# Third layer's routing: places by counted thresholds in token order, scatters added to the residual

## The chip, the cores and the metric

One Trainium2 chip, one NeuronCore of it. The kernel runs eight stages (four layers, each an attention and a feed-forward) in one launch. The metric is the device time of the whole launch in microseconds.

## The reference

The part that matters is the feed-forward of the third layer: mixture-of-attention routing. x has 2 batches, 1024 tokens, 256 features. For each batch and each of 4 gates, 256 tokens are chosen as queries and 128 as keys, attend, and are scattered back.

```python
def _L2_ffn_ref(x, w_qr, w_kvr, w_q, w_kv, w_out, null_kv, null_token):
    NQ, NK, H, DH = (256, 128, 8, 64)
    q_logits = jnp.einsum('bnd,gd->bgn', x, w_qr)
    q_top, q_idx = jax.lax.top_k(q_logits, NQ)
    kv_logits = jnp.einsum('bnd,gd->bgn', x, w_kvr)
    kv_top, kv_idx = jax.lax.top_k(kv_logits, NK)
    ...                                  # attention over the chosen tokens
    o = jnp.einsum('bgne,gde->bgnd', o, w_out) * jax.nn.sigmoid(q_top)[..., None]
    summed = jnp.zeros_like(x).at[b2, flat_idx].add(flat_o)
    counts = jnp.zeros((b, n), x.dtype).at[b2, flat_idx].add(1.0)[..., None]
    return jnp.where(counts > 0, summed / jnp.clip(counts, 1e-05), null_token)

x = x + jnp.tanh(g_ffn[2]) * _L2_ffn_ref(_layernorm(x, axis=-1), ...)
x = x + jnp.tanh(g_xattn[3]) * _L3_xattn_ref(_layernorm(x, axis=-1), ctx_1024, ctx_1024)
```

## The kernel before

Each stage is one or more blocks. In a block every engine has its own instruction stream, the streams meet through semaphores, and a barrier of all engines closes the block. Tokens lie in 16 tiles of 128 partitions; `c.x` is the residual by token, `c.xn` the normalised copy by token, `c.xnT` the same by feature. The order of work is the order in which the code is written; nothing plans it.

`layer2_routed` has three parts.

1. **Routing** (lines 2584 to 2647). TensorE makes the logits of 16 rows (2 batches x 4 gates x queries and keys) by 1024 tokens, one row to a partition. VectorE then finds the largest 256 of every row in 32 rounds of `max` (the eight largest, line 2629) and `match_replace` (line 2631 strikes them out). After 16 rounds the struck ones are the 128 of the key rows. Five steps (lines 2637 to 2646) turn the marks into each token's place in its list, `pos` (row layout). TensorE transposes places and sigmoids into token layout (line 2608), ScalarE copies them out (lines 2619, 2620) as `posT` and `sigT`.
2. **The pairs** (lines 2684 to 2937). For each of 8 pairs (batch, gate): TensorE gathers the chosen tokens by one-hot matmuls, makes keys, values and queries, attends (helpers at lines 392 to 502) in two halves of 128 queries, and scatters the result by one-hot matmuls (line 2763) into PSUM. VectorE builds one-hots (`choose`, `lay_back`), takes maxima, normalises (`att_normalise`, lines 477 and 483), splits the projected output into two parts (`finish`, lines 2907 and 2909) and, in `send_back` (lines 2888, 2890), adds the scattered rows, times the sigmoid, into an accumulator that lies in `xnT`. GpSimd copies the last key's column.
3. **Mean, residual, normalisation** (`mean` at line 2944 and `norm_and_turn` at line 206). A block of its own. For each of 16 tiles VectorE divides by the count, adds the null token where the count is 0, adds the gated result to the residual and takes statistics; then ScalarE takes the square root of the variances, VectorE inverts and centres, TensorE transposes (line 267) and ScalarE copies out (line 256). SyncE loads the last layer's weights (`load_l3f`) meanwhile.

The fourth layer's attention follows (lines 3010 on).

## Time and profile before

| | us |
|---|---|
| median of 3 runs | 2459.62 |
| lowest and highest | 2454.72, 2461.33 |
| the profiled execution, its own time | 2460.48 |
| its span, first to last instruction | 2458.6 |
| TensorE busy | 1931.2 (79%) |
| VectorE busy | 1247.7 (51%) |
| ScalarE busy | 786.1 (32%) |
| GpSimd busy | 362.2 (15%) |

PE is TensorE's matmuls, PEld its weight loads, DVE VectorE, ACT ScalarE, POOL GpSimd, SP SyncE. Times inside the span count from its first instruction. PEclk is the granted TensorE clock as a share of 2.4 GHz, so 0.50 is 1.2 GHz. An f32 matmul of the source appears as two instructions; a transpose, or a bf16 matmul, as one. A row "128x512 f32<-..." gives partitions and elements to a partition. In a timeline the bracket at the end is the idle time of that engine before the instruction, and who ended it.

### The profile page before, as it was taken

The page shows a single profiled execution, that of the slowest core. Times are in us where ns is not written, and L with a number is a line of the kernel's source. Part 1 is how long each engine was busy: PE and PEld are TensorE (multiplying, and loading weights), DVE is VectorE, ACT ScalarE, POOL GpSimd, SP SyncE. Part 2 cuts the span into 40 slices and gives each one's busy share as a digit, 9 for nine tenths or more (in the row PEclk, how much of TensorE's full clock was granted, in tenths as well). Part 3 has the DMA queues.
Part 4 walks back from the last instruction along what each step waited for, and adds up shares of the span by engine and source line. Part 5 has one row for each costly group of instructions (what it writes and reads, how often), then busy time and mean ns, then how long its engine had stood idle before and what let it go on. Part 6 is the DMA issues. An engine that isn't in the chain of part 4 may idle for free. (4 is left out here: it accounts for less than half of the span.)

```text
span 2458.6 us, 34324 instructions
## 1 busy us (share of the span) xinstructions
PE 1931.2 (79%) x12064; PEld 1423.9 (58%) x12064; DVE 1247.7 (51%) x2371; ACT 786.1 (32%) x1879; POOL 362.2 (15%) x569
## 2 busy tenths in 40 slices
PE   4699699976999975099989997699971079999376
PEld 2477455543333434099989995688860068888352
DVE  5887322225677744022222224677756835444668
ACT  2366011102333324023323322466630023233155
POOL 0222011110111012611111114011220000000024
PEclk9799699988999987599999999899996579999687
DMA  2100100000000020388787872100000012121101
GB/s 85 65 2 2 39 0 0 0 0 5 0 1 1 0 84 0 140 319 309 296 345 277 305 303 63 48 1 2 1 1 1 0 65 86 44 86 41 36 1 35
DMA packets 48165, 189.82 MB, mean 77 GB/s; under 512 B 5811, under 2 KB 31771, under 8 KB 36908
## 3 DMA queue, kind: packets, MB, share of 16 engines
q0 software_dynamic: 14304, 131.08, 14.1%
q1 hardware_dynamic: 33748, 57.23, 6.7%
q8 instruction: 71, 1.16, 0.2%
q14 instruction: 42, 0.34, 0.0%
HBM read 171.72 MB, written 16.58 MB: 77 GB/s over the span
## 5 line engine op out<-in xcount | busy, mean ns | idle before, releaser
L2126 PEld LDWEIGHTS bank<-weights_b,expert_weights 128*128 128x128 f32 x2496 | 328.4, 194 | 16.7 <-issue 1.7
L2126 PE MATMUL bank<-weights_b,expert_weights 128*128 128x128 f32 x2496 | 333.5, 277 | 1.1 <-ACT weights_b L2157 1.1
L2186 DVE TENSOR_TENSOR weights_b<-weights_b,bank 128x128 f32<-128x128 f32 x312 | 89.7, 288 | 349.5 <-ACT weights_b L2168 348.2
L2168 ACT ACTIVATE weights_b<-bank 128x128 f32<-128x128 f32 x312 | 86.6, 278 | 295.5 <-PE bank L2126 292.2
L1149 PE MATMUL bank<-xn_feat,weights_b 128*128 x320 | 148.3, 607 | 4.1 <-DVEq L1283 4.1
L2136 PE MATMUL bank<-xn_feat,weights_b 128*128 128x256 f32 x416 | 126.6, 386 | 6.7 <-DVE weights_b L2186 6.5
L1173 DVE TENSOR_TENSOR hidden<-silu,bank 128x512 f32<-128x512 f32 x40 | 27.5, 688 | 159.4 <-ACT silu L1167 158.4
L1149 PEld LDWEIGHTS bank<-xn_feat,weights_b 128*128 128x128 f32 x320 | 62.4, 196 | 67.3 <-issue 65.1
L2468 ACT ACTIVATE p_l<-p_l,least_l 128x154 f32<-128x154 f32 x256 | 82.1, 410 | 56.2 <-DVE least_l L2507 56.2
L1416 PE MATMUL bank<-xn_feat,weights_a 128*128 128x512 f32 x192 | 92.4, 604 | 5.7 <-DVE slot_attn L1538 5.7
L1167 ACT ACTIVATE silu<-bank 128x512 f32<-128x512 f32 x40 | 23.9, 598 | 211.9 <-PE bank L1151 174.6
L1950 POOL DMA_INDIRECT expert_weights<-in_L_gate_up,expert_rows x39 | 36.9, 947 | 359.3 <-PE bank L2126 326.4
L1159 PE MATMUL bank<-weights_b,hidden 128*128 128x256 f32 x320 | 82.0, 404 | 8.7 <-DVE hidden L1177 8.7
L2608 PE MATMUL bank<-ident,place_rows 16*128 16x16 f32 x8 | 1.0, 265 | 107.2 <-DVE place_rows L2646 107.2
L267 PE MATMUL bank<-ident,xn_tok 128*128 128x128 f32 x96 | 17.5, 367 | 79.8 <-DVE xn_tok L244 79.8
L2498 DVE TENSOR_TENSOR p_l<-bank,normed_again_then_keys 128x462 f32<-128x462 f32 (+1 forms) x96 | 50.0, 578 | 56.6 <-PE bank L2383 56.6
L1159 PEld LDWEIGHTS bank<-weights_b,hidden 128*128 128x128 f32 x320 | 60.4, 197 | 27.1 <-issue 19.4
L2136 PEld LDWEIGHTS bank<-xn_feat,weights_b 128*128 128x128 f32 x416 | 63.4, 193 | 10.8 <-issue 10.8
L2061 PE MATMUL bank<-ident,weights_b 128*128 128x128 f32 x78 | 15.4, 281 | 68.6 <-DMA weights_b<-sorted_x 68.6
L1416 PEld LDWEIGHTS bank<-xn_feat,weights_a 128*128 128x128 f32 x192 | 36.5, 193 | 53.9 <-issue 47.4
L2935 POOL COPY pl_r<-weights_a 128x8 f32<-128x8 f32 x16 | 3.1, 192 | 428.2 <-ACT weights_a L421 428.2
L2136 PE MATMUL bank<-weights_b 128*128 128x256 f32 x208 | 64.1, 390 | 2.1 <-DVE weights_b L2186 0.3
(495 smaller groups left out, 4229.3 us busy)
## 6 DMA issues: line engine op xcount, KB each, us to landing
weights_b<-in_L_gates SPq DMA_DIRECT2D x8, 2048.0 KB, 7.8
sorted_x<-weights_b SPq DMA_DIRECT2D x1, 4992.0 KB, 16.5
weights_b<-sorted_x SPq DMA_DIRECT2D x39, 128.0 KB, 8.4
sorted_y<-weights_b SPq DMA_DIRECT2D x39, 128.0 KB, 8.0
weights_a<-place_rows_wide SPq DMA_DIRECT2D x8, 512.0 KB
x_tok<-in_x SPq DMA_DIRECT2D x1, 2048.0 KB
out_x<-x_tok SPq DMA_DIRECT2D x8, 256.0 KB, 2.1
consts<-in_consts SPq DMA_DIRECT2D x1, 1344.0 KB
```

Of the source, the lines that this page charges most:

```text
L1149: mm = pe.matmul(c.banks[bank[p]][:, :], w(k), rhs(k), start=(k == 0), stop=(k == KD - 1))
L1159: mm = pe.matmul(c.banks[banks[tt // 2]][:, tt % 2 * D:(tt % 2 + 1) * D], hT[:, tt * P:(tt + 1) * P], wd, start=first and tt % 2 == 0, sto ...
L1167: act.activation(sg[:, p, :], c.banks[GATE[p]][:, :], ACT.Silu).then_inc(s["silu_done"], 1)
L1173: ins = dve.tensor_tensor(hT[:, p, :], sg[:, p, :], c.banks[UP[p]][:, :], ALU.mult)
L1416: pe.matmul(c.banks[bank][:, :], whh[:, k, cols[i]], sl(k, n), start=(k == 0), stop=False)
L1950: pool.indirect_dma_start(wexp[:, q % RING, :], None, c.dram["L1_gate_up"], bass.IndirectOffsetOnAxis(ap=erow[:, q:q + 1], axis=0)).then_i ...
L2126: mm = pe.matmul(c.banks[m % 4][:, j * SG:(j + 1) * SG], w[:, o:o + P], xsT[:, p, k, :], start=(k == 0), stop=(k == KD - 1), skip_group_ch ...
L2136: pe.matmul(c.banks[YB_[p]][:, 0:D], hT[:, m % 4, :], wdown[p][:, m * D:(m + 1) * D], start=(m == 0), stop=(m == EB - 1)).then_inc(s["down ...
L2168: act.activation(sg[:, m % 4, :], c.banks[m % 4][:, 0:SG], ACT.Silu).then_inc(s["silu_done"], 1)
L2186: dve.tensor_tensor(hT[:, m % 4, :], sg[:, m % 4, :], c.banks[m % 4][:, SG:2 * SG], ALU.mult).then_inc(s["h_ready"], 1)
L2468: e = act.activation(v, v, ACT.Exp, bias=least[:, t % 2, n:n + 1])
L2498: dve.tensor_tensor(heads(p[:, t % RING, :, :], e, js), score_bank(t, g, e)[:, 0:len(js) * M].rearrange("p (j n) -> p j n", n=M), mb[:, t ...
```

## The change

**Routing.** Logits are made in token layout (128 tokens on partitions, 16 rows along the free axis, 8 tiles): 32 source matmuls of 8 columns each. The threshold of every row, its k-th largest value, is found by a search over the bits of a float: in each of 11 rounds VectorE compares all 128 x 8 x 16 logits with 8 candidates for each row (two instructions of 128x512, f32 in, bf16 out), TensorE adds the marks over all tokens by a matmul with ones (8 bf16 matmuls of 128 columns, after one of a single row that sets the sum to minus the wanted count), and VectorE keeps the largest candidate whose count is enough. A first count of the logits that are at least 0 says which rows have a negative threshold; for those the signs are turned. Then the places: marks for above and equal, a scan along the tiles, a matmul with a strictly lower triangle for the tokens before within a tile, ties in token order, eight small steps, and transposes of `posT` into the row layout `pos`, which is needed for the store to memory. A table of 400 KB of constants is loaded.

**Pairs.** The gate, the mean and the sigmoid are folded into one factor for every token and row (`shares`, after the second maxima of pair 0), `send_back` adds straight into `c.x`, the null token is added in pairs 0 and 1 (`add_null`, 8 instructions each, after `finish`), and batch 0 gets its statistics in pair 4 (`norm_first`) and is centred in pair 5 (`centre_first`); GpSimd takes the inverse root in between. In the last pair the statistics of batch 1 follow each sum.

**After the pairs.** The block of means is gone. What is left: aggregates of 8 tiles, root on GpSimd in two halves, 8 centrings, 32 transposes of which the first 16 wait for nothing, 8 copies by ScalarE, and the load of the last weights.

The core of the diff (indentation shortened):

```diff
+W = RADIX * NR
+tab = c.sb(prep, "select_table", [P, 2 * NR + 4 * W + 2 * ST_ * NR])
+kvec, turned_k, digits = tab[:, 0:NR], tab[:, NR:2 * NR], tab[:, 2 * NR:2 * NR + W]
+powers = [tab[:, 2 * NR + n * W:2 * NR + (n + 1) * W] for n in (1, 2, 3)]
+inside = tab[:, 2 * NR + 4 * W:2 * NR + 4 * W + 2 * ST_ * NR]
...
+        sp.dma_start(tab[:, :], c.dram["L2_select"]).then_inc(s["tab_loaded"], 16)
...
+        for t in range(ST_):
+            for b in range(B):
+                for k in range(KD):
+                    mm = pe.matmul(c.banks[0][:, t * NR + b * 2 * GATES:t * NR + (b + 1) * 2 * GATES],
+                                   c.xnT[:, k, b * S + t * P:b * S + (t + 1) * P],
+                                   wr[:, k, b, b * 2 * GATES:(b + 1) * 2 * GATES],
+                                   start=(k == 0), stop=(k == KD - 1), skip_group_check=True)
+        mm.then_inc(s["logits"], 1)
+        pe.wait_ge(s["ones_ready"], 1)
+        pe.wait_ge(s["compared"], 1)
+        for t in range(ST_):
+            mm = pe.matmul(c.banks[CB][:, 0:NR], ones[:, :], cmp[:, t, 0:NR], start=(t == 0), stop=(t == ST_ - 1))
+        mm.then_inc(s["zero_counted"], 1)
+        for n in range(rounds):
+            for half in range(2):
+                pe.wait_ge(s["compared"], 2 + 2 * n + half)
+                if half == 0:
+                    pe.matmul(c.banks[CB][:, 0:W], c.ones[0:1, :], less[:, :], start=True, stop=False)
+                for t in range(half * ST_ // 2, (half + 1) * ST_ // 2):
+                    mm = pe.matmul(c.banks[CB][:, 0:W], ones[:, :], cmp[:, t, :], start=False, stop=(t == ST_ - 1))
+            mm.then_inc(s["counted"], 1)
...
+        pe.wait_ge(s["ahead_ready"], 1)
+        n_ = 2 * NR * ST_
+        pe.matmul(c.banks[PB][:, 0:n_], before[:, :], ind[:, :], start=True, stop=False)
+        pe.matmul(c.banks[PB][:, 0:n_], ones[:, :], ahead[:, :], start=False, stop=True)
+        pe.matmul(c.banks[CB][:, 0:NR], ones[:, :], by_row(cum[:, 0:NR * ST_])[:, :, ST_ - 1], start=True,
+                  stop=True).then_inc(s["placed"], 1)
+        pe.wait_ge(s["pos_ready"], 1)
...
+        act.wait_ge(s["logits"], 1)
+        of = c.banks[0][:, 0:ST_ * NR].rearrange("p (t n) -> p t n", n=NR)
+        act.activation(lg[:, :, :], of, ACT.Copy).then_inc(s["evac"], 1)
+        act.activation(sigT[:, :, :], of, ACT.Sigmoid)
+        act.wait_ge(s["turned"], 1)
+        act.activation(pos[:, 0:CH], c.banks[3][0:NR, :], ACT.Copy)
...
-        for stage in range(2):
-            with dve.Fori(0, NKV // 8) as i:
-                n = stage * (NKV // 8) + i
-                dve.max(best[:, :], lg[:, :]).then_inc(s["best_ready"], 1)
-                held(dve, s["best_ready"], n + 1, s["gate_dve"])
-                dve.match_replace(lg[:, :], best[:, :], lg[:, :], PICKED).then_inc(s["replaced"], 1)
-                held(dve, s["replaced"], n + 1, s["gate_dve"])
-            if stage == 0:
-                dve.tensor_scalar(early[:, :], lg[:, :], PICKED, None, ALU.is_equal).then_inc(s["step"], 1)
...
+        steps = [0]
+        def step(ins):
+            steps[0] += 1
+            ins.then_inc(s["step"], 1)
+            dve.wait_ge(s["step"], steps[0])
+        def wide(v):
+            return v.unsqueeze(1).broadcast_to([P, RADIX, NR])
+        def per_token(v):
+            return v.unsqueeze(1).broadcast_to([P, ST_, NR])
+        def compare(of):
+            h = ST_ // 2
+            for half in range(2):
+                ts = slice(half * h, (half + 1) * h)
+                dve.tensor_tensor(cmp[:, ts, :].rearrange("p t (d r) -> p t d r", d=RADIX),
+                                  mag[:, ts, :].unsqueeze(2).broadcast_to([P, h, RADIX, NR]),
+                                  by_digit(of).unsqueeze(1).broadcast_to([P, h, RADIX, NR]),
+                                  ALU.is_ge).then_inc(s["compared"], 1)
+        def keep(n, of):
+            dve.wait_ge(s["counted"], n + 1)
+            step(dve.scalar_tensor_tensor(out=held_[:, :], in0=c.banks[CB][:, 0:W], scalar=0.0, in1=of,
+                                          op0=ALU.is_ge, op1=ALU.mult))
+            step(dve.tensor_reduce(low, held_[:, :].rearrange("p (d r) -> p r d", d=RADIX), AX.X, ALU.max))
+        dve.wait_ge(s["evac"], 1)
+        dve.tensor_scalar(cmp[:, :, 0:NR], lg[:, :, :], 0.0, None, ALU.is_ge).then_inc(s["compared"], 1)
+        dve.wait_ge(s["tab_loaded"], 16)
+        dve.wait_ge(s["zero_counted"], 1)
+        step(dve.tensor_tensor(neg, c.banks[CB][:, 0:NR], kvec, ALU.is_lt))
+        step(dve.tensor_scalar(sgn, neg, -2.0, 1.0, ALU.mult, ALU.add))
+        step(dve.tensor_tensor(mag[:, :, :], lg[:, :, :], per_token(sgn), ALU.mult))
+        step(dve.tensor_tensor(kk, neg, turned_k, ALU.mult))
+        step(dve.tensor_tensor(kk, kk, kvec, ALU.add))
+        step(dve.tensor_scalar(by_digit(less[:, :]), kk[0:1, :].unsqueeze(1).broadcast_to([1, RADIX, NR]), -1.0, None, ALU.mult))
+        for n in range(3):
+            of = powers[0]
+            if n:
+                of = cand[:, :]
+                step(dve.tensor_tensor(by_digit(of), by_digit(powers[n]), wide(low), ALU.mult))
+            if n == 2:
+                step(dve.tensor_scalar(of, of, FLT_MAX, None, ALU.min))
+            compare(of)
+            keep(n, of)
+        step(dve.tensor_tensor(by_digit(base[:, :]), by_digit(digits), wide(low), ALU.mult))
+        for n in range(3, rounds):
+            finer = 2.0 ** -min(3 * (n - 2), 23)
+            step(dve.scalar_tensor_tensor(out=by_digit(cand[:, :]), in0=by_digit(base[:, :]), scalar=finer, in1=wide(low),
+                                          op0=ALU.mult, op1=ALU.add))
+            compare(cand[:, :])
+            keep(n, cand[:, :])
+        step(dve.tensor_tensor(low, low, sgn, ALU.mult))
+        n_ = NR * ST_
+        over, same = by_row(ind[:, 0:n_]), by_row(ind[:, n_:2 * n_])
+        for to, op in ((over, ALU.is_gt), (same, ALU.is_equal)):
+            step(dve.tensor_tensor(to.rearrange("p r t -> p t r"), lg[:, :, :], per_token(low), op))
+        step(dve.tensor_tensor_scan(cum[:, :], inside, ind[:, :], 0.0, ALU.mult, ALU.add))
+        dve.tensor_tensor(ahead[:, :], cum[:, :], ind[:, :], ALU.subtract).then_inc(s["ahead_ready"], 1)
+        dve.wait_ge(s["placed"], 1)
+        step(dve.tensor_tensor(need, kvec, c.banks[CB][:, 0:NR], ALU.subtract))
+        wanted = need.unsqueeze(2).broadcast_to([P, NR, ST_])
+        over_at, same_at = by_row(c.banks[PB][:, 0:n_]), by_row(c.banks[PB][:, n_:2 * n_])
+        step(dve.tensor_tensor(few[:, 0, :, :], same_at, wanted, ALU.min))
+        step(dve.tensor_tensor(few[:, 1, :, :], same_at, wanted, ALU.is_lt))
+        step(dve.tensor_tensor(few[:, 0, :, :], few[:, 0, :, :], over_at, ALU.add))
+        step(dve.tensor_tensor(few[:, 1, :, :], few[:, 1, :, :], same, ALU.mult))
+        step(dve.tensor_tensor(few[:, 1, :, :], few[:, 1, :, :], over, ALU.add))
+        step(dve.scalar_tensor_tensor(out=few[:, 2, :, :], in0=few[:, 0, :, :], scalar=1.0, in1=few[:, 1, :, :],
+                                      op0=ALU.add, op1=ALU.mult))
+        dve.tensor_scalar(posT[:, :, :].rearrange("p t r -> p r t"), few[:, 2, :, :], -1.0, None,
+                          ALU.add).then_inc(s["pos_ready"], 1)
+        dve.wait_ge(s["turned"], 2)
+        dve.tensor_copy(pos[:, CH:S], c.banks[4][0:NR, :])
...
+    def shares():
+        for b in range(B):
+            dve.tensor_scalar(msk[:, b, :, :], posT[:, :, b * 2 * GATES:b * 2 * GATES + GATES], 0.0, None,
+                              ALU.is_ge).then_inc(s["step"], 1)
...
+        dve.wait_ge(s["step"], 8)
+        for b in range(B):
+            q = slice(b * 2 * GATES, b * 2 * GATES + GATES)
+            dve.tensor_tensor(share[:, :, q], sigT[:, :, q], part[:, b * ST_:(b + 1) * ST_].unsqueeze(2).broadcast_to(
+                [P, ST_, GATES]), ALU.mult).then_inc(s["shared"], 1)
+    def add_null(b):
+        for t in range(b * ST_, (b + 1) * ST_):
+            dve.scalar_tensor_tensor(out=tok(c.x, t), in0=nul[:, :], scalar=fill[:, t:t + 1], in1=tok(c.x, t),
+                                     op0=ALU.mult, op1=ALU.add).then_inc(s["nulled"], 1)
+    def statistics(t):
+        dve.bn_stats(c.stats[:, t, 0:6], tok(c.x, t)).then_inc(s["stat"], 1)
     def send_back(i):
         for f in range(ST_ // 2):
             dve.wait_ge(s["scattered"], 4 * i + f + 1)
-            if i % GATES and f == 0:
-                dve.wait_ge(s["summed"], 4 * i)
+            if f == 0:
+                if i:
+                    dve.wait_ge(s["summed"], 4 * i)
+                dve.wait_ge(s["shared"], B)
+                dve.wait_ge(s["nulled"], ST_ * (i // GATES + 1))
             for u in range(2):
                 t = 2 * f + u
-                to = tok(acc, i // GATES * ST_ + t)
-                src = c.banks[OB[1 - f % 2]][:, u * D:(u + 1) * D]
-                sig_ = sigT[:, t, row(i):row(i) + 1]
-                if i % GATES == 0:
-                    ins = dve.tensor_scalar(to, src, sig_, None, ALU.mult)
-                else:
-                    ins = dve.scalar_tensor_tensor(out=to, in0=src, scalar=sig_, in1=to, op0=ALU.mult, op1=ALU.add)
+                to = tok(c.x, i // GATES * ST_ + t)
+                ins = dve.scalar_tensor_tensor(out=to, in0=c.banks[OB[1 - f % 2]][:, u * D:(u + 1) * D],
+                                               scalar=share[:, t, row(i):row(i) + 1], in1=to, op0=ALU.mult, op1=ALU.add)
             ins.then_inc(s["summed"], 1)
+            if i == PAIRS - 1 and f:
+                dve.wait_ge(s["summed"], 4 * i + f)
+                for u in range(2):
+                    statistics(ST_ + 2 * f - 2 + u)
+    def norm_first():
+        dve.wait_ge(s["summed"], 4 * GATES)
+        for t in range(ST_):
+            statistics(t)
+        for t in range(ST_):
+            dve.wait_ge(s["stat"], t + 1)
+            dve.bn_aggr(c.stats[:, t, 6:8], c.stats[:, t, 0:6]).then_inc(s["aggr"], 1)
+    def centre_first():
+        dve.wait_ge(s["rstd"], 1)
+        for t in range(ST_):
+            dve.tensor_scalar(tok(c.xn, t), tok(c.x, t), c.stats[:, t, 6:7], c.stats[:, t, 7:8], ALU.subtract, ALU.mult)
...
+        if i == 0:
+            shares()
         att_normalise(c, dve, s, a, m, 2 * i, 0)
         finish(2 * i)
+        if i < B:
+            dve.wait_ge(s["step"], 7)
+            add_null(i)
+        if i == GATES:
+            norm_first()
+        if i == GATES + 1:
+            centre_first()
         att_normalise(c, dve, s, a, m, 2 * i + 1, 1)
     finish(T - 1)
     send_back(PAIRS - 1)
...
+        if t == 2 * GATES + 1:
+            var = c.stats[:, 0:ST_, 7]
+            pool.wait_ge(s["aggr"], ST_)
+            pool.tensor_tensor(var, var, c.eps.broadcast_to([P, ST_]), ALU.add).then_inc(s["eps_added"], 1)
+            pool.wait_ge(s["eps_added"], 1)
+            pool.tensor_tensor(var, var, c.neg_half.broadcast_to([P, ST_]), ALU.pow).then_inc(s["rstd"], 1)
...
+    for t in range(ST_, T):
+        dve.bn_aggr(c.stats[:, t, 6:8], c.stats[:, t, 0:6]).then_inc(s["aggr"], 1)
+    for h in range(2):
+        dve.wait_ge(s["rstd"], h + 1)
+        for t in range(ST_ + 4 * h, ST_ + 4 * h + 4):
+            dve.tensor_scalar(tok(c.xn, t), tok(c.x, t), c.stats[:, t, 6:7], c.stats[:, t, 7:8],
+                              ALU.subtract, ALU.mult).then_inc(s["xn_ready"], 1)
...
+        pool.wait_ge(s["aggr"], 4 * h + 4)
+        pool.tensor_tensor(var, var, c.eps.broadcast_to([P, 4]), ALU.add).then_inc(s["eps_added"], 1)
+        pool.wait_ge(s["eps_added"], h + 1)
+        pool.tensor_tensor(var, var, c.neg_half.broadcast_to([P, 4]), ALU.pow).then_inc(s["rstd"], 1)
...
+        if j >= H:
+            pe.wait_ge(s["xn_ready"], 2 * (j - H + 1))
```

## Rows read from the trace of the kernel before

**Rows 1.** The page, part 5: the largest idle time of PE.

```profile
L2608 PE MATMUL bank<-ident,place_rows 16*128 16x16 f32 x8 | 1.0, 265 | 107.2 <-DVE place_rows L2646 107.2
```

**Rows 2.** Windows: us, each engine busy (x instructions), PEclk, DMA share, GB/s.

```profile
1860.00:1965.80 105.80, 0.04 (x1) 0.05 (x1) 85.89 (x102) 1.53 (x3) 0.00 (x0) 0.52 0.00 0
...
1985.00:2296.00 311.00, 291.10 (x1794) 249.76 (x1793) 133.04 (x345) 100.07 (x401) 3.08 (x16) 0.95 0.15 53
2297.00:2335.00 38.00, 6.34 (x36) 6.11 (x37) 32.87 (x103) 6.83 (x11) 0.67 (x2) 0.55 0.18 57
```

**Rows 3.** Timeline (start, length, idle before) where the routing starts.

```profile
1851.50 7.04 PE L2602 MATMUL bank<-xn_feat,routing_weights 128*16 128x512 f32 x16 [3.33 <-DMA routing_weights<-in_L_routing]
```

**Rows 4.** Groups by form, DVE, 1840 to 2345: busy us, mean ns, idle before.

```profile
L2629 DVE MAX8 best<-logit_rows 16x8 f32<-16x1024 f32 x32 | 38.9, 1216 | 23.0 <-DVE logit_rows L2631 14.4 <-ACT logit_rows L2615 8.6
L2631 DVE MATCH_REPLACE8 logit_rows<-best,logit_rows 16x1024 f32<-16x1024 f32 x32 | 38.3, 1197 | 0.0
...
L2890 DVE SCALAR_TENSOR_TENSOR xn_feat<-bank,sigmoid_tok,xn_feat 128x256 f32<-128x256 f32 x48 | 21.0, 479 | 10.0 <-PE bank L2763 9.4
...
L2860 DVE TENSOR_TENSOR l_null_values<-null_values,consts 8x512 f32<-8x512 f32 x8 | 5.4, 673 | 0.0
...
L197 DVE COPY xn_feat<-bank 128x512 f32<-128x512 f32 x4 | 2.8, 692 | 6.5 <-PE bank L190 6.5
...
L2642 DVE TENSOR_TENSOR_SCAN chosen<-row_ones,logit_rows 16x1024 f32<-16x1024 f32 x1 | 2.3, 2278 | 0.0
```

**Rows 5.** Timeline where the selection ends.

```profile
1967.85 0.27 ACT L2620 ACTIVATE sigmoid_tok<-bank 128x128 f32<-128x128 f32 x1
```

**Rows 6.** Windows of line 1135, PE and its weight loads: 16-column f32 matmuls.

```profile
262.00:264.00 2.00, 2.00 (x19) 2.00 (x19) 1.00 0.00 0
266.00:268.00 2.00, 2.00 (x11) 2.00 (x11) 0.50 0.00 0
```

**Rows 7.** Timeline, DVE: steps that wait for one another, first layer's routing.

```profile
273.22 0.17 DVE L1097 COPY route_work<-route_work 128x16 f32<-128x16 f32 x1
273.43 0.43 DVE L1098 TENSOR_TENSOR route_work<-route_work 128x256 f32<-128x256 f32 x1
273.89 0.42 DVE L1099 TENSOR_TENSOR route_work<-route_work 128x256 f32<-128x256 f32 x1
```

**Rows 8.** Timeline, PE: bf16 matmuls of 128 columns.

```profile
2387.51 1.03 PE L3342 MATMUL bank<-ident_whole,down_whole_rows 128*128 128x128 bf16 x8 [2.96 <-ACT down_whole_rows L3388]
```

**Rows 9.** Windows of the same matmuls, line 3342.

```profile
2387.40:2389.50 2.10, 1.03 (x8) 0.77 (x8) 0.50 0.00 0
```

**Rows 10.** DMA issues: KB each, median us to landing.

```profile
weights_b<-in_L_gates SPq DMA_DIRECT2D x8, 2048.0 KB, 7.8
```

**Rows 11.** Timeline, pair 0: VectorE after `finish(0)`, and TensorE's line 494.

```profile
2024.14 0.42 DVE L2909 TENSOR_TENSOR gate_out_halves<-bank,gate_out_halves 128x256 fp32r<-128x256 f32 x1
...
2026.78 0.69 DVE L483 TENSOR_TENSOR weights_a<-bank,rsum_r 128x512 f32<-128x512 f32 x1 [2.10 <-PE bank L469]
...
2029.60 0.14 PEld L494 LDWEIGHTS bank<-ident,weights_a 128*128 128x128 f32 x1 [0.24 <-issue]
```

**Rows 12.** Timeline: the last scatter's sums, and the next block's first instruction.

```profile
2293.87 1.81 DVE L2890 SCALAR_TENSOR_TENSOR xn_feat<-bank,sigmoid_tok,xn_feat 128x256 f32<-128x256 f32 x4 [0.56 <-PE bank L2763]
2296.65 1.00 SPq L87 DMA_DIRECT2D weights_b<-in_L_ffn_w_gate  x2
```

**Rows 13.** Timeline, end of the means and the normalisation after them.

```profile
2323.28 0.75 DVE L226 BATCH_NORM_STATS2 stats<-x_tok 128x6 f32<-128x256 f32 x2
2323.95 1.15 DVE L239 BATCH_NORM_AGGREGATE stats<-stats 128x2 f32<-128x6 f32 x16
...
2325.78 5.26 DVE L244 TENSOR_SCALAR xn_tok<-x_tok,stats 128x256 f32<-128x256 f32 x16
...
2331.11 2.06 ACT L256 ACTIVATE xn_feat<-bank 128x512 f32<-128x512 f32 x4 [0.23 <-PE bank L267]
```

**Rows 14.** Timeline, fourth layer: centring after the root on GpSimd.

```profile
2360.18 1.06 DVE L3180 TENSOR_SCALAR xn_tok<-x_tok,stats 128x256 f32<-128x256 f32 x2 [1.43 <-POOL stats L3252]
```

148 lines of the change are left out of this document (81 added, 67 removed).

## The prediction

> **What bounds the kernel now.** The first look is the page's list of costly groups: TensorE, the busiest engine, has one wait of 107.2 us, for VectorE's last step of the selection [rows 1]. The windows by stage say what kind of stretch that is: in 105.8 us of selecting, TensorE has 0.04 us of work and VectorE 85.9, and the granted clock is 0.52 [rows 2]. The groups by form give its content: 32 `max` at 1.216 us and 32 `match_replace` at 1.197 us [rows 4]. Each works on 16 of 128 partitions and 1024 elements, and nothing else runs, so what leaves this chain leaves the span. The pairs after it are the opposite case: TensorE 291 of 311 us busy, VectorE 133 [rows 2]; VectorE work put there costs only where TensorE soon waits for it. The last stretch, 2297 to 2335, is VectorE's again, 32.9 of 38 us [rows 2]. So there are two stretches in which to win and one in which to lose. The page's chain of waits covers only the last percent of the span and doesn't help here.
>
> **Routing, removed.** From the first logit matmul at 1851.50 [rows 3] to ScalarE's last copy, 1967.85 + 0.27 = 1968.12 [rows 5], it is 116.6 us.
>
> **Routing, added.** I follow the one chain of the new code.
>
> Logits: 32 source matmuls, so 64 instructions, each with a full weight load and only 8 columns. The nearest rows are line 1135's, 16 columns: 19 in 2 us at clock 1.00 (0.105 each), 11 at 0.50 (0.18 each) [rows 6]. These rows also show that a stretch of such narrow f32 matmuls, back to back, loses the full clock: granted 1.00 in the window 262 to 264, 0.50 in 266 to 268. I take the change in the middle of what lies between, 3.9 us at full clock (37 instructions) and 27 x 0.18 = 4.8 us, together 8.7, so to 1860.1; all fast gives 6.7, all slow 11.7. The old logits took 7.04 [rows 3]. ScalarE's copy of 128x128 is 0.27 [rows 5]: 1860.4.
>
> Sign: one comparison (0.3), 8 bf16 matmuls at 0.10 and a drain of 0.3 (1.1), six small steps. Steps that wait for one another start 0.21 us apart for 128x16 and 0.46 for 128x256 [rows 7]; 128x128 lies between, 0.33. Four small, one wide and one of a single row (0.28) are 1.4. In all 2.8, to 1863.2. The table of 400 KB must have landed by then. It is issued some 12 us earlier, and 2048 KB take 7.8 us to land [rows 10]; hidden.
>
> A round: the candidates 0.33; two comparisons of 512 elements with f32 inputs, 0.673 each by the 8x512 row [rows 4], the second started 0.60 after the first when nothing holds it, so 1.27 + 0.04; the count read from PSUM and multiplied 0.33, the reduction 0.33. VectorE alone: 2.30. TensorE's part that sticks out: 8 bf16 matmuls of 128 columns take 1.03 us at clock 0.50 [rows 8, 9], so 0.10 apart and 0.31 long. The first half (two f32 instructions of one row at 0.18, four at 0.10, hand-over 0.05) is 0.81 against 0.60 of cover, 0.2 late; then 3 x 0.10 + 0.31 + 0.05. That is 0.85, and the round 3.15. At the full clock I take the f32 pair and the bf16 ones at about half, 0.5, round 2.8. Which clock? The PE share of a round is about 1.2 of 3.15 us, in pieces, with weight loads of one matrix of ones. The nearest row is again line 1135, which was busy throughout and still fell to 0.50 [rows 6]. I take the half clock. Eleven rounds are 34.7, and 0.3 for the extra minimum and the step table against the missing first candidate: 35.0, to 1898.2. Ends: 29 (full clock, wide steps at 0.30) and 42 (0.6 more a round, for access patterns of four dimensions that no row of before shows; nearest are the plain ones of rows 4, and that is why I take those).
>
> Places: sign back 0.2, two marks 0.66, scan of 256 elements 0.6 (1024 took 2.28 [rows 4]), difference 0.42, matmuls of 256 columns and their drain 0.8, one small step and seven of 128x128 2.5, eight f32 transposes at half clock about 2.0, VectorE's copy 0.69 [rows 4]: 8.0, to 1906.2. **Gain: 1968.1 - 1906.2 = 61.9**, ends 54 and 69.
>
> One rule of the notes speaks against a chain like this. The Trainium skill, "VectorE: DVE Perf Modes", section "The DRAIN you can't avoid", has every VectorE operation followed by a flush of about its duration less 266 ns. For the chained 128x256 steps of 0.42 us the rows show starts 0.46 apart, where the rule would have about 0.6, so the trace disagrees. By the rule, an estimate from that page, each comparison of 0.67 us would cost 0.4 more, 9 us in all, and the time would be near 2379; the sum goes by the rows.
>
> **Pairs, added.** No work here is free by itself; the cover is TensorE's queue. `shares` (about eleven small steps, 1.9 us) stands where VectorE idles until the values are made, and TensorE goes on with a gather of 6 us. `add_null` is the largest: 8 instructions of 128x256, 0.44 apart as in the row of four in 1.81 [rows 12], 3.6 us. It starts after line 2909 at 2024.14 + 0.42 [rows 11] and ends at 2028.1; then line 477 (0.2) and line 483 (0.69) end at 2029.1. TensorE asks for that result with line 494 at 2029.60 [rows 11], having been on keys and values of the next pair. Half a microsecond is left. Before, line 483 was done at 2027.5. `norm_first` (eight statistics at 0.34, eight aggregates at 0.07: 3.3 us) and `centre_first` (eight at 0.33: 2.7) [rows 13] stand in the same gap and are shorter. The root of batch 0 queues on GpSimd behind the column copy of tile 9, and the next copy it could delay comes a third of a pair later. `send_back` for the first pair of a batch changes its form, not its length. I book nothing, with ends 0 and +6; with all cover gone it is 1.9 + 2 x 3.6 + 3.3 + 2.7 = 15.1.
>
> At the end of pair 7 the statistics are in the open. VectorE sums 2, 2, 4 tiles with TensorE between, and ended at 2293.87 + 1.81 = 2295.68 [rows 12]. With 0.75 us for each two statistics [rows 13], the second pair ends 2294.1, the third 2295.7, the fourth 2297.4, the last statistics 2298.1: 2.4 later. The barrier takes 2296.65 - 2295.68 = 0.97 [rows 12], so the next block starts at 2299.1 for 2296.65.
>
> **After the pairs.** Before, the transposed activations were complete at 2331.11 + 2.06 = 2333.17 [rows 13]. Now: four aggregates 0.35 (sixteen took 1.15 [rows 13]); 1.43 us from aggregates of four tiles to the centring by way of GpSimd [rows 14]: 2300.9. Meanwhile transposes and copies of the first half run, 8 us of nothing waited for. The second root follows at 1.3 us, 2302.2; the first four centrings overlap it, and beside GpSimd they were slower, 1.06 for two instead of 0.33 each [rows 14, 13], so the second four start at 2303.0 and end 2304.3. Four transposes (0.7) and a copy (0.6) behind: 2305.8. **Gain 2333.2 - 2305.8 = 27.4**, ends 24 and 29. The tail of the pairs is in it. What is late next is the load of the last weights, issued at 2299.1 for 2296.65, and needed some 27 us sooner by VectorE's maxima of the weights; before they had 45 us for it and loads of that size land in under 8 [rows 10]. Still covered.
>
> **The sum.** 61.9 + 0 + 27.4 = 89.3 off the profiled execution's own 2460.48 gives 2371.2. The median of the runs is 0.86 lower than that execution: **2370**.
>
> **Rivals.**
> A. TensorE keeps 2.4 GHz in the rounds. For it: each round has ten matmuls with full weight loads and no long gap. Against it: line 1135 [rows 6]. It saves 0.35 x 11 = 3.9, and 2 more in logits and transposes; the first gather after it would start warm too, some 2 us: 2362.
> B. VectorE's inserted work in the pairs is not covered. The margin behind `add_null` is 0.5 us and comes from one row; a clock drop after a stall would make it worse. All 15.1 exposed: 2385.
> C. VectorE pauses behind its long steps. In the old loop it stood idle 14.4 us in 30 turns between a `match_replace` and the next `max`, 0.48 each [rows 4]; I read that as the loop's branch, since the straight chain shows 0.03 to 0.04 [rows 7]. If it is the length of the instruction instead, the two comparisons of a round bring 0.48 each: 0.96 x 11 = 10.6, and about 1 behind the rounds: 2382. The rule of "VectorE: DVE Perf Modes" in the Trainium skill would be such a mechanism.
> D. Slower than before. The break-even is 89.3 / 11 = 8.1 us more a round. The one place that could hold it is the comparison, with two broadcast inputs of four dimensions: it would have to take 4.7 us instead of 0.67, seven times. At 5.3 each it gives 3.15 + 9.3 = 12.4 a round, 13 us slower than before: 2473. Nothing in the rows points to it.
> E. The change doesn't do what it says: the number of rounds is fixed, so there is no data on which it could stop early or late. What could fail is that the transposes of the first half wait after all, behind the slow second root; that costs 3: 2373, inside the forecast.
>
> **How the numbers follow.** Forecast (half clock, covered) 62%, its own range 2362 to 2379. A 17%, B 8%, C 8%, D 1%, other mixtures that end between 2350 and 2395 4%. To hold 8 in 10, I take in A and a part of B and C: 2357 to 2385. Runs of this kernel differ by about 0.3% (7 us), which is what a measurement can tell from no change. Every case but D is 3% or more below before: faster 0.985, same 0.005, slower 0.01.
>
> **What would show it.** Right: 22 comparisons near 0.67 us; rounds 3.0 to 3.3 apart; PEclk near 0.5 from about 1856 on; the pairs' stretch still 327 us long from the end of routing to the last sum; the block behind them 7 us instead of 36.5. Wrong: rounds over 3.8 us (patterns), line 494 waiting for line 483 in pairs 0, 1, 4 and 5 (cover), a root on GpSimd over 2 us, or a stretch further on that has moved by more than 3 us, which would be a clock or a load that I have not followed.

## The result, and the profile after

| | before | after |
|---|---|---|
| median of 4 runs each, us | 2460.47 | 2380.28 (2377.47 to 2383.03) |
| ratio after / before, 95% interval | | 0.9679 (0.9659 to 0.9698) |
| profiled execution, us (its span) | 2460.48 (2458.6) | 2379.32 (2377.5) |

About 80 us are gone. The first view is the windows by stage: logits, rounds, pairs, block behind the pairs (length; busy time and count of each engine; granted clock; DMA).

```profile
1854.00:1868.00 14.00, 13.81 (x64) 13.73 (x64) 0.00 (x0) 0.00 (x0) 0.00 (x0) 0.50 0.08 27
1870.60:1910.40 39.80, 19.32 (x110) 13.93 (x110) 24.92 (x57) 0.00 (x0) 0.00 (x0) 0.50 0.00 0
1936.00:2244.00 308.00, 286.92 (x1792) 246.48 (x1792) 148.72 (x403) 100.02 (x401) 4.92 (x18) 0.97 0.15 53
2245.00:2252.00 7.00, 5.35 (x32) 5.13 (x32) 3.44 (x17) 4.49 (x8) 2.68 (x6) 0.76 0.84 239
```

The logits alone are 14 us of TensorE at 1.2 GHz, where the old ones took 7.04 [rows 3]. The rounds are a stretch that no engine fills: VectorE 24.9 and TensorE 19.3 of 39.8 us, in turns, all at clock 0.50. The pairs look as before [rows 2]: VectorE has 16 us more work there, TensorE is 93% busy as it was. The block behind the pairs is 7 us where it was 37.

The timeline shows ScalarE's copy behind the logits and, after the sign step, the first round (start, length, engine, line, operation, count, idle before and what ended it):

```profile
1868.05 0.28 ACT L2665 ACTIVATE logit_tok<-bank 128x128 f32<-128x128 f32 x1 [16.89 <-PE bank L2631]
...
1870.61 1.29 DVE L2689 TENSOR_TENSOR at_least<-logit_upright,select_table 128x512 bf16<-128x512 f32 x2
...
1871.36 0.79 PE L2645 MATMUL bank<-count_wanted,ones 1*128 1x128 f32 x2 [2.27 <-DVE at_least L2689]
...
1872.08 1.03 PE L2647 MATMUL bank<-at_least,ones_half 128*128 128x128 bf16 x8
1873.15 0.29 DVE L2696 SCALAR_TENSOR_TENSOR thresholds_held<-bank,select_table 128x128 f32<-128x128 f32 x1 [1.25 <-PE bank L2647]
```

Both comparisons are done at 1870.61 + 1.29 = 1871.90, and VectorE waits 1.25 us for the count. Until 1872.08, 0.18 us later, TensorE is still held by the pair of one-row f32 matmuls that began at 1871.36; only then do the eight counting matmuls start. A later round, as all eight of its kind:

```profile
1896.34 1.29 DVE L2689 TENSOR_TENSOR at_least<-logit_upright,thresholds 128x512 bf16<-128x512 f32 x2
...
1898.87 0.29 DVE L2696 SCALAR_TENSOR_TENSOR thresholds_held<-bank,thresholds 128x128 f32<-128x128 f32 x1 [1.24 <-PE bank L2647]
...
1899.93 1.29 DVE L2689 TENSOR_TENSOR at_least<-logit_upright,thresholds 128x512 bf16<-128x512 f32 x2
```

From comparison to comparison it is 1899.93 - 1896.34 = 3.59 us. Now VectorE's groups by form between 1868 and 1920 (count, then busy time and mean ns, then idle time before them):

```profile
L2689 DVE TENSOR_TENSOR at_least<-logit_upright,thresholds 128x512 bf16<-128x512 f32 x20 | 12.9, 688 | 0.3
L2698 DVE TENSOR_REDUCE select_rows<-thresholds_held 128x16 f32<-128x128 f32 x11 | 4.0, 366 | 0.4
L2696 DVE SCALAR_TENSOR_TENSOR thresholds_held<-bank,thresholds 128x128 f32<-128x128 f32 x10 | 2.9, 292 | 12.5 <-PE bank L2647 12.5
...
L2730 DVE TENSOR_TENSOR over_and_equal<-logit_tok,select_rows 128x128 bf16<-128x128 f32 x2 | 1.4, 724 | 0.1
```

The comparisons, with four-dimensional operands, took the 0.69 us that was forecast. The waits for the count are 12.5 us of ten rounds and 1.2 in the first. The two marks take 0.724 each, for a size that takes 0.29 elsewhere.

And the block behind the pairs, in the timeline:

```profile
2242.71 1.39 DVE L3007 BATCH_NORM_STATS2 stats<-x_tok 128x6 f32<-128x256 f32 x4
...
2245.14 5.35 PE L3146 MATMUL bank<-ident,xn_tok 128*128 128x128 f32 x32 [3.95 <-PEq L103]
...
2246.93 2.84 DVE L3116 TENSOR_SCALAR xn_tok<-x_tok,stats 128x256 f32<-128x256 f32 x8 [1.15 <-POOL stats L3130]
...
2249.12 2.10 ACT L3136 ACTIVATE xn_feat<-bank 128x512 f32<-128x512 f32 x4 [0.26 <-PE bank L3146]
```

The last statistics end at 2244.10 and ScalarE's last copy at 2251.22: 7.12 us, where it was 2333.17 - 2295.68 = 37.49 [rows 12, 13].

**Where the 81.1 us of span went.**

| stretch | before | after | difference |
|---|---|---|---|
| start to first logit matmul | 1851.50 | 1854.18 | +2.7 |
| routing, to its last copy (1918.23 + 0.68) | 116.6 | 64.7 | -51.9 |
| pairs, to the last statistics | 327.6 | 325.2 | -2.4 |
| block behind | 37.5 | 7.1 | -30.4 |
| rest | 125.4 | 126.3 | +0.9 |

### The profile page after: what moved, and what is told of

Read it like the earlier page. It is cut to its first block and busy times, and to the rows that moved or that the text cites. A ratio compares the mean times of both kernels' runs of the same rounds, so it can differ in the third digit from the quotient of the medians.

```text
span 2377.5 us, 34409 instructions
## 1 busy us (share of the span) xinstructions
PE 1960.4 (82%) x12223; PEld 1453.1 (61%) x12225; DVE 1178.5 (50%) x2316; ACT 781.3 (33%) x1873; POOL 366.0 (15%) x577
## 5 line engine op out<-in xcount | busy, mean ns | idle before, releaser
L1149 PEld LDWEIGHTS bank<-xn_feat,weights_b 128*128 128x128 f32 x320 | 62.6, 197 | 67.5 <-issue 65.4
L1159 PEld LDWEIGHTS bank<-weights_b,hidden 128*128 128x128 f32 x320 | 60.3, 196 | 26.8 <-issue 19.3
L2136 PEld LDWEIGHTS bank<-xn_feat,weights_b 128*128 128x128 f32 x416 | 63.4, 193 | 10.7 <-issue 10.7
L1416 PEld LDWEIGHTS bank<-xn_feat,weights_a 128*128 128x128 f32 x192 | 36.6, 193 | 53.8 <-issue 47.3
L2370 PE MATMUL bank<-xn_feat,weights_a 128*128 128x128 f32 x512 | 61.1, 278 | 1.5 <-PEq L103 1.5
L2823 PE MATMUL bank<-chosen,xn_halves 128*128 128x384 f32 x256 | 50.3, 350 | 14.1 <-DVE chosen L2965 12.9
L2370 PEld LDWEIGHTS bank<-xn_feat,weights_a 128*128 128x128 f32 x512 | 58.3, 192 | 4.1 <-issue 4.1
```

The source lines that it names most:

```text
L1149: mm = pe.matmul(c.banks[bank[p]][:, :], w(k), rhs(k), start=(k == 0), stop=(k == KD - 1))
L1159: mm = pe.matmul(c.banks[banks[tt // 2]][:, tt % 2 * D:(tt % 2 + 1) * D], hT[:, tt * P:(tt + 1) * P], wd, start=first and tt % 2 == 0, sto ...
L1416: pe.matmul(c.banks[bank][:, :], whh[:, k, cols[i]], sl(k, n), start=(k == 0), stop=False)
L2136: pe.matmul(c.banks[YB_[p]][:, 0:D], hT[:, m % 4, :], wdown[p][:, m * D:(m + 1) * D], start=(m == 0), stop=(m == EB - 1)).then_inc(s["down ...
L2370: mm = pe.matmul(turn_bank(("q", t, h))[:, n * P:(n + 1) * P], wq[:, k, (4 * h + n) * P:(4 * h + n + 1) * P], c.xnT[:, k, t * P:(t + 1) * ...
L2823: mm = pe.matmul(c.banks[GB][:, 0:NQ + NKV], xhl[:, half, at:at + P], sel[:, t, :], start=(t == 0 and half == 0), stop=(t == ST_ - 1), ski ...
```

## The experiments

All start from the changed kernel unless said otherwise. The first number of a result is the median time, then come the ratio to the kernel before, on the same chip, and its 95% interval. In the profiled executions, "routing" below runs from the first logit matmul to SyncE's load of `null_keys`, the first thing behind it: 117.3 us before, 65.5 after. "The pairs" then run to SyncE's load of `in_L_ffn_w_gate`, and the block behind them from there to the fourth layer's first VectorE instruction.

The changed kernel itself was measured twice, 0.9679 (0.9659 to 0.9698) and 0.9664 (0.9650 to 0.9679), and every interval below overlaps one of them or both, but for those of the two halves and of the kernel with all four savings. So what one edit is worth is read from the routing of its one profiled execution, not from the times. That reading repeats well: in the three executions with the same routing code and the logits at half clock it was 65.47, 65.46 and 65.44 us.

**The halves of the change alone.** Two kernels: the new routing with the old pairs and tail, and the reverse.

```
 new_routing_old_tail: routing body of after; pairs, send-back and tail of before
 old_routing_new_tail: routing body of before; pairs, send-back and tail of after
```

> Only the routing is changed; pairs, means and normalisation are those of before. If the two parts add up, as the two traces say (routing from the first logit matmul to the last copy: 116.6 us before, 64.7 after), this is 51.9 us faster than before: ratio 0.979, about 2408. Rival: the drift of 2.7 us that the changed kernel's trace shows ahead of the routing is a cost of the change and not of one execution; then the gain is 49 and the first logit matmul starts near 1854 again, not near 1851.5.

> Only the pairs and what follows are changed, the routing is that of before. By the traces the last block shrank from 37.5 to 7.1 us and the end of the pairs grew by about 2.4: 28 to 31 us faster, ratio 0.988, about 2431. If shares, null token and statistics within the pairs were not covered by TensorE's queue, the stretch from the end of the routing to the last sum would be longer than the 327.6 us of before by more than 2.4, up to 15. The parts should sum to the whole within 3 us; if they don't, they interact through the clock.

New routing alone: 2403.49, 0.9776 (0.9760 to 0.9793), 55.6 below before; routing 65.5 us. New tail alone: 2434.55, 0.9901 (0.9884 to 0.9917), 24.5 below; block behind the pairs 6.9 us for 37.3. Together 80.1, what the whole change brings, so the halves don't interact beyond the noise, which is 5 to 6 us for such a sum. The second half's 24.5 is below the 28 to 31 that were expected. Its profiled execution, with a span of 2429.9, is 28.7 below that of before, and there 2.9 us went to the old logits, which this time took 9.95 us at a lower clock (in before 7.04 [rows 3]).

The two kernels also say what the inserted work costs in the pairs. From the load of `null_keys` to the start of the last scatter it is 317.3 us with the old pairs behind the new routing, 317.2 with the new pairs behind the old routing, and 317.2 with both new; only before, with 319.8, was longer. So `shares`, `add_null`, `norm_first` and `centre_first` together cost nothing that these executions show.

**The one-row pair out of the chain.** The starting value of each count doesn't depend on the comparisons. Its matmul for the next round is issued behind the present count, into another bank.

```diff
-    if half == 0:
-        pe.matmul(c.banks[CB][:, 0:W], c.ones[0:1, :], less[:, :], start=True, stop=False)
...
     mm.then_inc(s["counted"], 1)
+    if n + 1 < rounds:
+        pe.matmul(c.banks[CBS[(n + 1) % 2]][:, 0:W], c.ones[0:1, :], less[:, :], start=True, stop=False)
```

> The changed kernel, but the one-row f32 matmul that sets the sum to minus the wanted count is made for the next round behind the present round's matmuls, in a second bank, so that it no longer stands between the first comparison and its count. My reading of the round (3.59 us against 3.15 forecast) is that this pair holds TensorE 0.72 us from the first comparison's end, not 0.36. Then the count ends right behind the second comparison: the wait of VectorE falls from 1.25 to about 0.65, the round to 3.0, 6.5 us in all. Rival: TensorE's bf16 matmuls at 1.2 GHz are what the round waits for; then the wait falls by no more than 0.3 and the gain is under 3 us.

2374.39, 0.9656 (0.9640 to 0.9672); routing 59.5, 6.0 shorter. Its timeline:

```profile
1883.41 1.29 DVE L2692 TENSOR_TENSOR at_least<-logit_upright,thresholds 128x512 bf16<-128x512 f32 x2
1884.16 0.34 PEld L2648 LDWEIGHTS bank<-at_least,ones_half 128*128 128x128 bf16 x4 [1.41 <-DVE at_least L2692]
...
1884.76 0.34 PEld L2648 LDWEIGHTS bank<-at_least,ones_half 128*128 128x128 bf16 x4 [0.26 <-DVE at_least L2692]
...
1885.40 0.29 DVE L2699 SCALAR_TENSOR_TENSOR thresholds_held<-bank,thresholds 128x128 f32<-128x128 f32 x1 [0.70 <-PE bank L2648]
```

Now the first four counting matmuls run under the second comparison, and VectorE's wait is 0.70 for 1.25: 0.55 in each of 11 rounds, which is the 6.0 us. So the one-row pair's place in the chain cost 0.55 a round.

**Wide logits instead of narrow ones.** The weights and the activations trade places: 16 instructions of 512 columns, then ScalarE copies the rows, and 8 transposes turn them to token order.

```diff
-    for t in range(ST_):
-        for b in range(B):
-            for k in range(KD):
...
+    mm = pe.matmul(c.banks[5 + half][0:NR, :], wr[:, k, b, :], c.xnT[:, k, at:at + CH],
+                   start=(n == 0), stop=(n == 2 * KD - 1))
...
+    mm = pe.transpose(c.banks[0][:, t * NR:(t + 1) * NR], lgr[:, t * P:(t + 1) * P], c.ident[0:NR, 0:NR])
```

> The changed kernel with logits made as before (16 matmul instructions of 512 columns, 16 rows out), copied by ScalarE in two halves and turned by 8 small transposes into token order. Theory: the 64 narrow instructions cost 13.8 us because each needs its own load of 128x128 f32 weights, 0.216 apart at 1.2 GHz, where a full clock would give 0.105. Wide ones take 7.0 us at 2.4 GHz (line 2602 of before); with the copy and transposes about 9.3 us to the token-order logits for 14.1, so 4 to 5 us faster, and PEclk 1.00 by the end of the logits. Rival: the clock is low there for another reason (it was 0.50 in this trace before the first logit matmul); then the wide ones start at 0.50 too, take up to 14 us, and nothing is won.

2377.9, 0.9661 (0.9645 to 0.9678); routing 62.6, 2.9 shorter. The first three windows are the logits with their copies and transposes, the last is the rounds:

```profile
1856.00:1862.00 6.00, 5.61 (x7) 1.03 (x8) 0.00 (x0) 0.00 (x0) 0.00 (x0) 0.50 0.24 68
1862.00:1863.00 1.00, 1.00 (x3) 0.19 (x2) 0.00 (x0) 0.12 (x1) 0.00 (x0) 0.92 0.00 0
1863.00:1869.00 6.00, 4.39 (x24) 1.50 (x22) 0.61 (x4) 2.62 (x4) 0.00 (x0) 1.00 0.00 0
...
1871.00:1900.00 29.00, 13.74 (x80) 9.81 (x79) 18.16 (x43) 0.00 (x0) 0.00 (x0) 0.50 0.00 1
```

The wide stream begins at half clock as well, and rises to 1.00 after 6 us; the narrow one never does in its 14 us (the first window of after). So the narrow stream did not raise the clock here and the wide one did. The expectation had 4 to 5 us; at the low start the 16 wide instructions took 9.89 us and not 7.0.

What lowered the clock lies ahead of the logits, in the wait for the routing weights. In after, TensorE transposes tiles until 1851.0, then stands idle for 3.2 us. First two windows of after (length, TensorE's busy time, clock, DMA), then the same wait in before (length, busy time of five engines, clock, DMA):

```profile
1851.00:1853.00 2.00, 0.00 (x0) 1.00 0.00 0
1853.00:1855.00 2.00, 0.81 (x4) 0.55 0.63 143
```

```profile
1848.20:1851.50 3.30, 0.00 (x0) 0.00 (x1) 1.60 (x2) 0.16 (x1) 0.00 (x0) 1.00 0.06 10
```

The engine went idle at the full clock in each of the 13 profiled executions. In 11 of them the clock had fallen to 0.50 when the first logit matmul came; only in before and in a second execution of the changed kernel was it still 1.00. So the 7.04 us of the old logits [rows 3] is the exception: with the same old code in `old_routing_new_tail` they took 9.95. Why it falls in one execution and not in another is not shown. In the rounds of `row_logits` the clock is at 0.50 again: warm logits do not warm them.

**Both edits together** (no further change).

> Both savings together: logits by 512-column matmuls and eight small transposes (measured alone: 2.9 us from the first logit matmul to the copied logits), and the one-row matmul made a round ahead (measured alone: 6.0 us of routing). If they add up the routing takes 65.5 - 2.9 - 6.0 = 56.6 us and the whole is near 2371, ratio 0.964. Rival: the clock that the wide logits bring back makes the first rounds faster as well and it is 55 or less.

2369.69, 0.9642 (0.9625 to 0.9659); routing 56.8. They add up.

**Useless wide matmuls behind each count**, one or two per round, into a bank that nobody reads. They are meant to lie beside VectorE's turn and to test the clock alone (the diff is of the kernel with one).

```diff
     mm.then_inc(s["counted"], 1)
+    for extra in range(1):
+        pe.matmul(c.banks[7][:, :], c.ident[:, :], c.xnT[:, 0, 0:CH], start=True, stop=True)
```

> The changed kernel with one useless f32 matmul of 512 columns (two instructions, into a bank nobody reads) behind the count of each round, where TensorE idles 2.1 us. It asks what the 1.2 GHz of the rounds costs, and whether wide columns bring the clock back where narrow ones did not. Theory: PEclk rises to 1.00 within the first rounds; the one-row pair and the bf16 matmuls then take about half, VectorE's wait falls from 1.25 to about 0.7 in the rounds at full clock, 5 to 6 us in all, and the first gather starts warm, 2 more: ratio to before near 0.965. Rival: the clock stays at 0.50 with this much work too (1.7 us of 3.6 added), and the time is that of the changed kernel, within 1 us, since the added work fits the idle time.

> As warm_rounds, with two useless matmuls a round (four instructions of 512 columns). At 1.2 GHz they take 3.4 us, more than the idle 2.1, so a round at the low clock grows to about 4.9; at 2.4 GHz they take 1.7 and fit. If activity decides, the clock is at 1.00 from the second or third round and the whole is 4 to 7 us faster than the changed kernel. If it stays at 0.50, the rounds take 11 x 1.3 = 14 us more and the whole is near 2394.

With one: 2373.6, 0.9649 (0.9633 to 0.9665); routing 63.4. With two: 2371.83, 0.9652 (0.9635 to 0.9670); routing 59.6. The windows of the rounds with one, then with two:

```profile
1870.00:1896.00 26.00, 25.17 (x85) 12.58 (x86) 16.51 (x39) 0.00 (x0) 0.00 (x0) 0.50 0.00 1
1896.00:1902.00 6.00, 5.54 (x24) 2.77 (x24) 3.81 (x10) 0.00 (x0) 0.00 (x0) 0.68 0.00 0
```

```profile
1872.00:1878.00 6.00, 6.00 (x24) 3.13 (x24) 2.40 (x6) 0.00 (x0) 0.00 (x0) 0.58 0.01 3
1878.00:1884.00 6.00, 5.29 (x29) 2.55 (x27) 4.84 (x12) 0.00 (x0) 0.00 (x0) 1.00 0.00 0
```

With one, TensorE was 97% busy and still stayed at 0.50 for 26 us before it rose, so the expected rise within the first rounds did not come; with two, which left no gap between 1872 and 1878, it rose in the second round, about 4 us after the first useless one. At half clock the two did not fit beside VectorE: in the second round it waited 2.32 us. What a warm round is worth is in the timeline with two:

```profile
1890.97 1.29 DVE L2691 TENSOR_TENSOR at_least<-logit_upright,thresholds 128x512 bf16<-128x512 f32 x2
...
1891.72 0.48 PE L2645 MATMUL bank<-count_wanted,ones 1*128 1x128 f32 x2
...
1892.13 0.62 PE L2647 MATMUL bank<-at_least,ones_half 128*128 128x128 bf16 x8
...
1892.79 0.29 DVE L2698 SCALAR_TENSOR_TENSOR thresholds_held<-bank,thresholds 128x128 f32<-128x128 f32 x1 [0.53 <-PE bank L2647]
...
1893.84 1.29 DVE L2691 TENSOR_TENSOR at_least<-logit_upright,thresholds 128x512 bf16<-128x512 f32 x2
```

The wait is 0.53 instead of 1.25, the round (1893.84 - 1890.97) 2.87 instead of 3.59. The clock is the other way to the same 0.7 us.

**The marks.** Written in row order with a stride in the reading, instead of the reverse.

```diff
-    step(dve.tensor_tensor(to.rearrange("p r t -> p t r"), lg[:, :, :], per_token(low), op))
+    step(dve.tensor_tensor(to, lg[:, :, :].rearrange("p t r -> p r t"), low.unsqueeze(2).broadcast_to([P, NR, ST_]), op))
```

> The changed kernel, but the two marks of 128x128 (above, equal) are written in order and read across instead of read in order and written across. In the changed kernel each took 0.72 us, where 128x128 steps with bf16 or f32 results in order take 0.23 to 0.29. Theory: the strided bf16 write costs it; read across they take 0.29 each and the routing is 0.85 us shorter, 64.6 for 65.5. Rival: the stride costs as much on the reading side; then nothing changes.

A single time, without an interval: 2375.24. The mark took 0.37, where 0.29 was expected and it had taken 0.72:

```profile
1906.94 0.77 DVE L2730 TENSOR_TENSOR over_and_equal<-logit_tok,select_rows 128x128 bf16<-128x128 f32 x2
1907.74 0.69 DVE L2731 TENSOR_TENSOR_SCAN over_and_equal_summed<-select_table,over_and_equal 128x256 bf16<-128x256 f32 x1
1908.47 0.29 DVE L2732 TENSOR_TENSOR over_and_equal_ahead<-over_and_equal_summed,over_and_equal 128x256 bf16<-128x256 bf16 x1
```

Of the 0.72 of a mark, then, 0.36 went with the stride from the bf16 write to the reading. Routing was 64.7, 0.7 shorter, below what the times of whole runs tell apart.

**How much cover the pairs have.** In front of `add_null`, eight steps of the same size that leave `x_tok` as it is; `add_null` waits for them, which the lines below don't show.

```diff
     def add_null(b):
+        for t in range(b * ST_, (b + 1) * ST_):
+            dve.scalar_tensor_tensor(out=tok(c.x, t), in0=tok(c.x, t), scalar=1.0, in1=tok(c.x, t),
+                                     op0=ALU.mult, op1=ALU.max)
```

> The changed kernel with add_null's 8 instructions of 0.44 us doubled in pairs 0 and 1 (the extra ones take the larger of x and x, which changes nothing). It asks how much cover is left. The trace of the changed kernel has line 483 end just before line 494 wants it in these pairs, and line 494's waits are as before. Theory: about 0.5 us is left, so of 3.6 us each 3.1 come through, 6 us in all: pairs near 331 for 325, the whole near 2386. Rival: TensorE can take other work of its queue first, and the added work is hidden again, within 1 us of the changed kernel.

2383.63, 0.9699 (0.9682 to 0.9715); in the profiled executions the pairs took 331.3 us where they took 325.4. Pair 0, first in after, then here:

```profile
1973.16 3.24 DVE L3003 SCALAR_TENSOR_TENSOR x_tok<-null_wide,counts,x_tok 128x256 f32<-128x256 f32 x8
...
1976.77 0.69 DVE L483 TENSOR_TENSOR weights_a<-bank,rsum_r 128x512 f32<-128x512 f32 x1 [0.26 <-DVE rsum_r L477]
...
1978.27 0.14 PEld L494 LDWEIGHTS bank<-ident,weights_a 128*128 128x128 f32 x1 [0.24 <-issue]
```

```profile
1969.72 2.76 DVE L3003 SCALAR_TENSOR_TENSOR x_tok<-x_tok 128x256 f32<-128x256 f32 x8
...
1976.14 0.69 DVE L483 TENSOR_TENSOR weights_a<-bank,rsum_r 128x512 f32<-128x512 f32 x1 [0.26 <-DVE rsum_r L477]
...
1976.98 0.63 PE L494 MATMUL bank<-ident,weights_a 128*128 128x128 f32 x4 [1.56 <-DVE weights_a L483]
```

In after, line 483 ends at 1977.46 and TensorE comes for it at 1978.27: 0.81 us of cover left. With the eight added steps, 2.76 us, TensorE waits 1.56 us there. Over all 64 instructions of line 494 the waits for line 483 were 2.0 us, two of them, in after, as before, and here:

```profile
  DVE weights_a L483: 3.9, 3
```

The cover is real and it ends: 0.81 us were left, where the prediction had half a microsecond. The cost seen directly is the 1.56 us of pair 0; another 0.35 of the waits lies in the last pair, where nothing was inserted. The pairs' 331.3 us is the number that was expected, but in part by luck: of the 5.9 us, 1.9 is the last scatter, which here ran at the low clock (6.19 us for 4.32). Up to that scatter it is 321.4 us against 312.9 to 318.4 in the ten other executions with the new pairs, 3.0 beyond the longest of them. In pair 1 no wait is seen, because TensorE came late itself: between 2009.8 and 2013.0 its clock was 0.56, and line 2841 took 3.37 us for 2.00. Whether the added work brought that on is not shown.

**The changed kernel once more, beside all four savings** (wide logits, count ahead, two useless matmuls a round, marks read across), on one chip.

> The changed kernel itself, unaltered, on the chip of the two runs beside it. The stages that no edit touches have so far differed from execution to execution by up to 3.6 us ahead of the routing and 6.6 us in the pairs. Theory: that is the clock's dips, which fall at other places each time; then this execution again has the routing at 65.5 us to 0.1 and the block behind the pairs at about 7, while the stretch ahead and the pairs move by some us, and the time is 2377 to 2384. Rival: the 2.7 us ahead of the routing belongs to the changed kernel; then the first logit matmul is at 1854.2 again.

> Wide logits with small transposes, the one-row matmul a round ahead, two useless matmuls a round to hold the clock, and the marks read across. Alone they took 2.9, 6.0, 5.9 and (expected) 0.85 us off the routing of 65.5. The one-row matmul and the clock overlap: with the pair out of the way a round waits 0.70 at 1.2 GHz and perhaps 0.45 at 2.4. Theory: rounds of 2.75 us, routing 53 to 55 us, the first gather at the full clock, the whole 2362 to 2368, ratio 0.961. Rival: the useless matmuls now stand in the way of the first half's count, since TensorE's queue is no longer empty when the comparison is done; then it is no faster than the two savings without them, 2370.

Changed kernel: 2377.24, 0.9664 (0.9650 to 0.9679). All savings: **2367.51, 0.9627 (0.9614 to 0.9640)**, about 10 us below it; of the kernels with further edits this is the only one whose interval lies clear of both of the changed kernel's. Its routing is 54.8 us. The windows of its first rounds and the others:

```profile
1868.00:1874.00 6.00, 6.00 (x22) 2.92 (x21) 2.79 (x8) 0.00 (x0) 0.00 (x0) 0.61 0.00 0
1874.00:1905.00 31.00, 27.40 (x132) 12.85 (x130) 24.69 (x60) 0.00 (x0) 0.00 (x0) 1.00 0.00 1
```

VectorE now works 24.7 of 31 us, and its groups by form show 6.8 us of waits for ten counts:

```profile
L2709 DVE SCALAR_TENSOR_TENSOR thresholds_held<-bank,thresholds 128x128 f32<-128x128 f32 x10 | 2.9, 292 | 6.8 <-PE bank L2653 6.8
```

Useless matmuls and count ahead overlap in what they save: with both, the round is 2.84, hardly less than the 2.87 of warmth alone. By the timeline the one-row pair has to wait for the useless ones in front of it:

```profile
1879.58 1.94 PE L2656 MATMUL bank<-xn_feat,ident 128*128 128x512 f32 x4
...
1880.83 1.29 DVE L2702 TENSOR_TENSOR at_least<-logit_upright,thresholds 128x512 bf16<-128x512 f32 x2
...
1881.44 0.48 PE L2658 MATMUL bank<-count_wanted,ones 1*128 1x128 f32 x2
...
1881.86 0.72 PE L2653 MATMUL bank<-at_least,ones_half 128*128 128x128 bf16 x8
```

So the counting matmuls start 1.03 us behind the comparison's start; it was 1.16 with warmth alone (1892.13 against 1890.97) and 0.75 with count ahead alone (1884.16 against 1883.41). What all four bring over the two clean edits, 0.9642 on another chip, is no more than the intervals.

The changed kernel's second profiled execution also bears on the +2.7 ahead of routing: it isn't the change's. Its first logit matmul came at 1851.33, and that of the kernel with the new routing alone at 1850.95. Its routing was 63.9 us, not the 65.5 to 0.1 that was expected; the whole difference is in the logits, 12.23 us for 13.82, their first 3 us at 0.85:

```profile
1851.00:1854.00 3.00, 2.67 (x20) 2.67 (x21) 0.00 (x0) 0.00 (x0) 0.00 (x0) 0.85 0.52 137
1854.00:1864.00 10.00, 9.56 (x45) 9.46 (x45) 0.10 (x1) 0.39 (x2) 0.00 (x0) 0.50 0.00 0
```

This stream began at the full clock and was at 0.50 within 3 us, so the narrow logits did not keep it either.

## Why the prediction was right where it was, and wrong where it was

The forecast of 2370 was 10 us too low, and the range held the time. By spans 89.3 was forecast and 81.1 measured. The routing alone is 10.0 short; that the rest nearly cancels is luck: the pairs came 4.8 us better than booked, the start and the end 3.6 worse. By its steps:

- **Routing, removed:** right, it is a reading.
- **Logits, the failed term.** Forecast 8.7 us, 37 instructions at full clock. Measured 64 in 13.82, 0.216 each, and 0.50 throughout: +5.1, beyond even the end called "all slow". Two errors. The price at half clock, 0.18, came from a count of line 1135 in a window [rows 6] and was 0.036 too small, 1 us for the 27 instructions that I had put there. And I let the other 37 run at the full clock, as if the stream began there, 4.1 us. The wait ahead of the logits had no place in the sum: TensorE's clock fell to 0.50 in it in 11 of 13 executions. Where it did not, in `changed_again`, the narrow logits took 12.23 us, still more than "all slow".
- **Sign step:** 2.61 with the copy (1868.00 to 1870.61) for 3.1. Right.
- **The rounds, the other failed term.** Forecast 3.15, measured 3.59, 39.8 for 35.0 in all: +4.8. VectorE's own part was right, 2.34 for 2.30: comparisons 0.69 each and 0.60 apart, other steps 0.29 to 0.37 for 0.33. TensorE's was not: the pair of one-row f32 matmuls was booked at 0.36, from the narrow ones of line 1135, and takes 0.72 before the bf16 ones go on. The sum had TensorE 0.2 late with four matmuls left; it was 0.18 late with all eight left, so VectorE waited 1.25 for the forecast 0.85. `count_ahead` takes the pair out of the chain and wins 0.55 a round, more than that excess.
- **Places:** 8.5 for 8.0. The two marks cost 0.8 more than forecast; the rest was a little shorter.
- Together the routing's gain was 51.9, not 61.9, and below its own low end of 54: the two ends for the rounds were wide enough, those of the logits weren't.
- **Pairs, nothing booked:** right in size and for the reason given. `add_null` took 3.24, line 494 waited no longer than before, and `null_twice` shows the cover's end. The stretch was 2.4 us shorter, not 2.4 longer: the last send-back met the full clock (32 instructions of its scatter in 4.32 us, before 6.14), and without that it would have been about even. The better comparison is between the kernels with one half of the change: up to the last scatter old and new pairs took the same, 317.3 and 317.2 us. From the load of `null_keys` on, the new pairs took 325.4 behind the new routing and the old ones 323.5, which is 2.0 for the 2.4 booked for the last statistics. `shares`, `norm_first` and `centre_first` were not tried by themselves.
- **Block behind:** 7.1 for 7.7, gain 30.4 against 27.4 + 2.4 for the tail that I had put into it. Right; with the old routing it is the same 6.9 us. The late load of the last weights cost nothing that the rows show.
- **Rival A (2.4 GHz in the rounds):** false as it stands, the rounds were at 0.50 in every profiled execution without useless matmuls. Its price was low: 0.35 a round forecast, 0.72 measured with two useless ones. Its second part, a warm first gather, did not come either: with two useless matmuls a round its 16 instructions took 4.38 us for 4.88 in after, and the next 16 took 3.06; with all savings the 16 took 5.15.
- **B, C, D, E:** not seen. For E, the 32 transposes of line 3146 ran without a pause from 2245.14 on. For C, the scan of 0.69 us is followed by the next step 0.04 later (1907.74 + 0.69 to 1908.47 in the kernel with the marks read across), like the short ones. By the Trainium skill, "VectorE: DVE Perf Modes", "The DRAIN you can't avoid", an estimate would be 0.4 behind it; this trace disagrees as that of before did.
- **Slips in the sums:** 1851.5 + 8.7 is 1860.2, not 1860.1; the places add up to 7.9, not 8.0; 2304.3 + 0.7 + 0.6 is 2305.6, not 2305.8. None of them matters.
- **What stays open:** why the clock falls in the wait ahead of the logits in 11 executions and not in the other two; nobody tried an earlier load of the routing weights. And the fourth layer's first matmuls: line 3196's first 16 took 4.03 us, which is 1.67 more than before and more than the +0.9 that the rest of the kernel lost. It is not the new place alone: of the 11 executions with the new tail seven had 4.03 us there and four 2.36, among them `marks_read_across`, whose code there is that of after.

## What to carry to other kernels

A serial selection that leaves TensorE idle can be counted on it instead, and the win is then set by the sum of both engines' turns: take out of TensorE's turn whatever doesn't depend on the other engine, down to a matmul of a single row. Price small matmuls by their own form and at half clock, and don't lend a stretch the clock that another kernel had there: look at the clock at the end of the wait in front of it, and in more than one execution. Bookkeeping on VectorE is free in a TensorE-bound stretch only up to a margin that one row shows; measure it by doubling the work.

## What the runs showed of the hardware that I had not expected

- Narrow f32 matmuls with full weight loads (8 columns) go 0.216 us apart at 1.2 GHz. 13.8 us of them back to back left the clock at 0.50, and begun at 1.00 they were at 0.50 within 3 us. Sixteen of 512 columns, also begun at 0.50, had 1.00 after 6 us.
- A pair of f32 matmuls of one row and 128 columns holds TensorE for 0.72 us at 1.2 GHz and 0.41 at 2.4 (1891.72 to 1892.13 in the kernel with two useless ones), more than four narrow counting matmuls.
- In an idle wait of 3.1 to 3.3 us ahead of the logits, TensorE's clock fell from 1.00 to 0.50 in 11 of 13 executions. Unchanged code behind it then took 9.95 us in one execution and 7.04 in another.
- Rounds in which TensorE is busy half the time stayed at 0.50, and with one wide useless matmul, 97% busy, they still did for 26 us. With two, and no gap, it was 1.00 about 4 us after the first of them. After the rounds it was not kept for the first gather.
- A strided bf16 write doubles a 128x128 step of VectorE, 0.72 against 0.37 when the stride is in the reading. The four-dimensional broadcast operands of the comparisons cost nothing: 0.69 for 512 elements, against 0.673 of the plain form [rows 4].
